# Four layer normalisations per group: applied by ScalarE with a scale and a shift instead of by GpSimd

## The edit

ScalarE now applies each normalisation as one activation (Identity with a scale and a bias per token) for each of the two tiles of a group. GpSimd computes the bias, -mean x rstd, in two 128x1 operations after the root. The steps `m1` and `o1` move from GpSimd's list to ScalarE's, with the waits they had, and the estimated durations given to `schedule` change. Gamma and beta (`m2`, `m3`, `o2`, `o3`) stay on GpSimd.

```diff
--- before.py
+++ after.py
@@ -59,11 +59,11 @@
     row("pt/P", .3, ["sexp/A"])
     row("pt/A", .42, ["pt/P"], ["z/P"])
     row("z/P", 1.4, ["pt/A", "v/A"])
-    row("z/D", 1.0, ["z/P", "ri/D"], ["m1/G"])
-    row("mstat/D", 1.5, ["z/D"], ["m1/G"])
-    row("mroot/G", .85, ["mstat/D"])
-    row("m1/G", 1.5, ["mroot/G"], ["y/P", "hr/G"])
-    row("m2/G", 1.35, ["m1/G"])
+    row("z/D", 1.0, ["z/P", "ri/D"], ["m1/A"])
+    row("mstat/D", 1.5, ["z/D"], ["m1/A"])
+    row("mroot/G", 1.4, ["mstat/D"])
+    row("m1/A", .85, ["mroot/G"], ["y/P", "hr/G"])
+    row("m2/G", 1.35, ["m1/A"])
     row("m3/G", 1.42, ["m2/G"])
     row("hr/G", 1.45, ["m3/G"], ["dn/D"])
     row("y/P", .45, ["m3/G"])
@@ -76,11 +76,11 @@
             ([f"up{q + 2}/D"] if q < 2 else []) + [f"dn{q}/P"])
         row(f"up{q}/D", .78, [f"up{q}/A"] + [p + "/D" for p in prev])
         row(f"dn{q}/P", 1.35, [f"up{q}/D"] + ([f"dn{q - 1}/P"] if q else []))
-    row("dn/D", .72, ["dn3/P", "hr/G"], ["o1/G"])
-    row("ostat/D", 1.5, ["dn/D"], ["o1/G"])
-    row("oroot/G", .85, ["ostat/D"])
-    row("o1/G", 1.5, ["oroot/G"], ["x.1/P", "z.1/D"] if l == 0 else [("res./D", NHS)])
-    row("o2/G", 1.35, ["o1/G"])
+    row("dn/D", .72, ["dn3/P", "hr/G"], ["o1/A"])
+    row("ostat/D", 1.5, ["dn/D"], ["o1/A"])
+    row("oroot/G", 1.4, ["ostat/D"])
+    row("o1/A", .85, ["oroot/G"], ["x.1/P", "z.1/D"] if l == 0 else [("res./D", NHS)])
+    row("o2/G", 1.35, ["o1/A"])
     row("o3/G", 1.42, ["o2/G"])
     return rows
 
@@ -190,7 +190,7 @@
 SHUTS |= {f"{n}/D": n for n in ("gx", "q", "k", "fv0", "fv1", "A0", "A1", "gz", "B0", "B1", "o", "ot")}
 SHUTS |= {"decay/D": "D", "st/A": "st", "gp/A": "gp", "res./D": "w", "mx/A": "mx", "router/D": "rl", "rank/D": "rk"}
 SHUTS |= {"el0/D": "eg0", "em0/D": "eu0", "el1/D": "eg1", "em1/D": "eu1", "ey/D": "ey"}
-ONCE = {"gp/A": ("stage/D",), "B0/D": ("stage/D",), "B1/D": ("stage/D",), "ews/S": ("o1.0/G",), "tab0/D": ("rank/D",)}
+ONCE = {"gp/A": ("stage/D",), "B0/D": ("stage/D",), "B1/D": ("stage/D",), "ews/S": ("o1.0/A",), "tab0/D": ("rank/D",)}
 
 
 def schedule(rows, groups, banks=8):
@@ -326,7 +326,7 @@
         nbias, rsum, rinv = ([sb(f"{n}{l}", [P, G]) for l in range(NL)] for n in ("nbias", "rsum", "rinv"))
 
 
-        NORM = {at: [sb(f"{n}_{at}", [P, G, *d]) for n, d in (("stat", (6,)), ("mv", (2,)), ("vare", ()), ("rstd", ()))]
+        NORM = {at: [sb(f"{n}_{at}", [P, G, *d]) for n, d in (("stat", (6,)), ("mv", (2,)), ("vare", ()), ("rstd", ()), ("shift", ()))]
                 for at in ("m0", "m1", "o0", "o1", "n", "f", "r")}
         minus_half = sb("minus_half", [P, G])
         zmax = sb("zmax", [P, G * HEADS])
@@ -1427,6 +1427,14 @@
                     act.wait_ge(*filled(g, name))
                     act.activation(dst, ps(g, name)[:] if src is None else src, ACT.Copy, **kw).then_inc(free[BANK[name, g]], 1)
 
+                def apply(g, at, src, dst, sem):
+
+                    _, _, _, rstd, shift = NORM[at]
+                    act.wait_ge(rstd_ready[at], 2 * g + 2)
+                    for j in range(G):
+                        i = act.activation(dst[:, j], src[:, j], ACT.Identity, scale=rstd[:, j:j + 1], bias=shift[:, j:j + 1])
+                    i.then_inc(sem, 1)
+
                 def high(g, name, hi, sem):
 
                     act.wait_ge(*filled(g, name))
@@ -1447,6 +1455,18 @@
                     elif stem == "v":
                         past(g - 1, f"z.{l}")
                         take(g, n, flat(VO[l]), scale=IWS)
+                    elif stem == "m1":
+                        if g:
+                            act.wait_ge(*filled(g - 1, f"y.{l}"))
+                            act.wait_ge(hr_ready[l], g)
+                        apply(g, f"m{l}", UM[l], HM[l], mid_step[l])
+                    elif stem == "o1":
+                        if l == 0 and g:
+                            act.wait_ge(*filled(g - 1, "x.1"))
+                            act.wait_ge(*taken(g - 1, "z.1"))
+                        elif l == 1 and g >= NHS:
+                            act.wait_ge(*taken(g - NHS, "w"))
+                        apply(g, f"o{l}", UO[l], (H[1], HS[g % NHS])[l], out_step[l])
                     elif stem == "pt":
                         past(g - 1, f"z.{l}")
                         take(g, n, flat(PT[l]), ps(g, n)[:, 0:G * P])
@@ -1585,14 +1605,6 @@
                     pool.wait_ge(var_ready[at], g + 1)
                     pool.tensor_tensor(NORM[at][3][:], NORM[at][2][:], minus_half[:], ALU.pow).then_inc(rstd_ready[at], 1)
 
-                def apply(g, at, src, dst, sem):
-
-                    _, mv, _, rstd = NORM[at]
-                    pool.wait_ge(rstd_ready[at], g + 1)
-                    for j in range(G):
-                        i = pool.tensor_scalar(dst[:, j], src[:, j], mv[:, j, 0:1], rstd[:, j:j + 1], ALU.subtract, ALU.mult)
-                    i.then_inc(sem, 1)
-
                 def scale(g, dst, l, n, before):
                     pool.wait_ge(before, g + 1)
                     scaled[0] += 1
@@ -1610,12 +1622,13 @@
                             pool.indirect_dma_start(EMB[:, j], None, emb,
                                                     bass.IndirectOffsetOnAxis(idx[:, G * g + j:G * g + j + 1], 0)).then_inc(emb_ready, 16)
                     elif stem in ("mroot", "oroot"):
-                        inverse_root(g, f"{stem[0]}{l}")
-                    elif stem == "m1":
-                        if g:
-                            pool.wait_ge(*filled(g - 1, f"y.{l}"))
-                            pool.wait_ge(hr_ready[l], g)
-                        apply(g, f"m{l}", UM[l], HM[l], mid_step[l])
+                        at = f"{stem[0]}{l}"
+                        inverse_root(g, at)
+                        pool.wait_ge(rstd_ready[at], 2 * g + 1)
+                        for j in range(G):
+                            i = pool.tensor_scalar(NORM[at][4][:, j:j + 1], NORM[at][1][:, j, 0:1], NORM[at][3][:, j:j + 1], -1.0,
+                                                   ALU.mult, ALU.mult)
+                        i.then_inc(rstd_ready[at], 1)
                     elif stem == "m2":
                         scale(g, HM[l], l, 0, mid_step[l])
                     elif stem == "m3":
@@ -1625,13 +1638,6 @@
                             pool.wait_ge(*taken(g - 1, f"dn.{l}"))
                         pool.wait_ge(mid_ready[l], g + 1)
                         pool.tensor_tensor(HR[l], HM[l], bdn[:, l:l + 1].to_broadcast([P, G, D]), ALU.add).then_inc(hr_ready[l], 1)
-                    elif stem == "o1":
-                        if l == 0 and g:
-                            pool.wait_ge(*filled(g - 1, "x.1"))
-                            pool.wait_ge(*taken(g - 1, "z.1"))
-                        elif l == 1 and g >= NHS:
-                            pool.wait_ge(*taken(g - NHS, "w"))
-                        apply(g, f"o{l}", UO[l], (H[1], HS[g % NHS])[l], out_step[l])
                     elif stem == "o2":
                         scale(g, (H[1], HS[g % NHS])[l], l, 2, out_step[l])
                     elif stem == "o3":
@@ -1684,7 +1690,7 @@
 
                 def stats(at, src, eps=EPS):
 
-                    stat, mv, vare, _ = NORM[at]
+                    stat, mv, vare = NORM[at][:3]
                     for j in range(G):
                         i = dve.bn_stats(stat[:, j], src[:, j])
                     link(i)
@@ -1695,7 +1701,7 @@
 
                 def apply(g, at, src, dst, sem):
 
-                    _, mv, _, rstd = NORM[at]
+                    _, mv, _, rstd, _ = NORM[at]
                     dve.wait_ge(rstd_ready[at], g + 1)
                     for j in range(G):
                         i = dve.tensor_scalar(dst[:, j], src[:, j], mv[:, j, 0:1], rstd[:, j:j + 1], ALU.subtract, ALU.mult)
```

## The program it belongs to

```python
def _layer_norm(x, gamma, beta):
    mu = jnp.mean(x, axis=-1, keepdims=True)
    var = jnp.var(x, axis=-1, keepdims=True)
    return gamma * (x - mu) / jnp.sqrt(var + EPS) + beta
...
for l in range(n_layers):
    residual = h
    q = h @ wq[l]
    k = h @ wk[l]
    v = h @ wv[l]
    wei = jnp.einsum('btd,bsd->bts', q, k) * inv_sqrt_d
    wei = jnp.where(causal[None], wei, neg_inf)
    attn = jax.nn.softmax(wei, axis=-1)
    out = jnp.einsum('bts,bsd->btd', attn, v)
    z = out @ wo[l]
    h = _layer_norm(residual + z, ga[l], ba[l])
    m = jax.nn.relu(h @ wup[l] + bup[l]) @ wdown[l] + bdown[l]
    h = _layer_norm(h + m, gm[l], bm[l])
```

## Baseline

| | us |
|---|---|
| time, median of 3 runs (2285.64 to 2286.94) | 2286.23 |
| time of the profiled execution | 2284.49 |
| span of the profiled execution | 2282.4 |
| TensorE busy | 2152.0 (94%) |
| VectorE busy | 1765.2 (77%) |
| GpSimd busy | 1506.6 (66%) |
| ScalarE busy | 1371.3 (60%) |

### Its profile

The page is one execution under the profiler, slowest core; times in us unless marked ns, Lnnn a source line. Parts: engine busy times, 40 slices in busy tenths (PEclk is TensorE's granted clock), DMA queues, the critical chain, the costliest instruction groups (busy, mean ns, idle before and its releaser), DMA issues. The chain is left out here.

```text
span 2282.4 us, 52030 instructions
## 1 busy us (share of the span) xinstructions
PE 2152.0 (94%) x18981; PEld 1894.2 (83%) x18981; DVE 1765.2 (77%) x4217; ACT 1371.3 (60%) x3091; POOL 1506.6 (66%) x1349
## 2 busy tenths in 40 slices
PE   3389999999999999999999999999997999999998
PEld 2278888888888888888888888888786888888887
DVE  3456788888888888888888888889887566665777
ACT  3456676666766666766667766666642455554555
POOL 0277867777767777677777677766412566664776
PEclk9599999999999999999999999999998999999999
DMA  6800011122211123111222111123343655744775
GB/s 178 308 11 10 11 48 66 61 71 87 82 66 61 62 74 103 64 64 61 68 82 89 66 61 61 66 98 126 112 160 132 202 173 172 252 129 112 220 219 185
DMA packets 135867, 243.71 MB, mean 107 GB/s; under 512 B 22848, under 2 KB 63744, under 8 KB 135616
## 3 DMA queue, kind: packets, MB, share of 16 engines
q1 hardware_dynamic: 98736, 157.87, 19.7%
q0 software_dynamic: 32400, 81.06, 12.0%
q10 hardware_dynamic: 4480, 1.46, 0.4%
HBM read 137.55 MB, written 138.15 MB: 121 GB/s over the span
## 5 line engine op out<-in xcount | busy, mean ns | idle before, releaser
L1472 ACT ACTIVATE arena<-bank,bupc 128x256 f32<-128x256 f32 (+1 forms) x1024 | 391.5, 489 | 167.1 <-PE bank L1184 165.2
L1274 PE MATMUL bank<-Wdn,arena 128*128 128x256 f16 x3072 | 369.8, 274 | 1.0 <-DVE arena L1744 1.0
L1184 PE MATMUL bank<-arena,Wup 128*128 128x256 f16 x3072 | 363.0, 273 | 3.8 <-DVE arena L1706 3.8
L1184 PEld LDWEIGHTS bank<-arena,Wup 128*128 128x128 f16 x3072 | 300.0, 98 | 39.2 <-DVE arena L1706 3.1
L1274 PEld LDWEIGHTS bank<-Wdn,arena 128*128 128x128 f16 x3072 | 297.1, 99 | 38.7 <-DVE arena L1744 1.3
L891 PE MATMUL bank<-arena 128*128 128x256 f16 x2760 | 320.3, 273 | 7.6 <-DMA arena<-x_pairs 6.5
L1593 POOL TENSOR_SCALAR arena<-arena,mv_o,rstd_o 128x256 f32<-128x256 f32 x128 | 182.8, 1432 | 210.1 <-issue 200.7
L891 PEld LDWEIGHTS bank<-arena 128*128 128x128 f16 x2760 | 269.0, 98 | 40.8 <-DMA arena<-x_pairs 9.1
L1428 ACT ACTIVATE arena<-bank 128x512 f32<-128x512 f32 (+2 forms) x352 | 196.7, 562 | 101.6 <-PE bank L1184 58.5
L1744 DVE TENSOR_TENSOR arena<-arena 128x512 f16<-128x512 f32 x256 | 185.5, 733 | 49.9 <-ACT arena L1472 48.3
L1654 POOL DMA_INDIRECT xs_by_expert<-arena,cur x128 | 127.5, 996 | 95.0 <-issue 66.7
(11 more groups left out here) (217 smaller groups left out, 4685.6 us busy)
## 6 DMA issues: line engine op xcount, KB each, us to landing
xs_by_expert<-zero SPq DMA_DIRECT2D x32, 2048.0 KB, 7.9
y_by_slot<-arena SPq DMA_DIRECT2D x71, 256.0 KB, 2.3
h_rows<-arena SPq DMA_DIRECT2D x32, 256.0 KB, 2.1
x_pairs<-arena SPq DMA_DIRECT2D x32, 256.0 KB, 2.0
arena<-x_pairs SPq DMA_DIRECT2D x32, 256.0 KB, 4.7
arena<-h_rows SPq DMA_DIRECT2D x32, 256.0 KB, 5.0
out<-arena SPq DMA_DIRECT2D x32, 256.0 KB, 2.8
expert_weights<-arena SPq DMA_DIRECT2D x10, 768.0 KB, 5.1
```

Of the source, the lines that this page charges most:

```text
L1184: i = pe.matmul(dst, lhs, rhs, start=(n == 0), stop=(n == len(pairs) - 1))
L1274: i = pe.matmul(ps(g, n)[:, j * D:(j + 1) * D], xa[:, k, j * P:(j + 1) * P], wa[:, k], start=q + j + k + p == 0, stop=q == 3 and j == G - ...
L1472: i = act.activation(dst[:, m], ps(g, n)[:, m * GT:(m + 1) * GT], ACT.Relu, scale=IWS, bias=bupc[:, l, 2 * q + m:2 * q + m + 1])
```

## Timing with the edit

Change in run time: -0.38%.

The kernel after takes 2276.56 us (median of 15 runs, 2268.18 to 2284.23) beside 2284.82 us for the kernel before (15 runs on the same chips, 2279.41 to 2291.49). The ratio is 0.9962 with a 95% interval of 0.9948 to 0.9977, which makes 8.7 us, give or take 3.3 us; the two medians lie 8.3 us apart. The span of the profiled execution went from 2282.4 to 2275.4 us.

The account below looks back on a forecast made before the run. TensorE was taken to set the time: the steady stretch should stand and the fill shrink by 3 us, with the new order shifting waits either way. Predicted: 2283 us, between 2271 and 2294 us.

Parts of the forecast that it names:

- the steady stretch: Dense part of the kernel, TensorE busy 100.00 of 100 us: it should stand, with ScalarE at about 76%, still below TensorE.
- The load that was to move: Per group of four normalisations: GpSimd sheds about 7.6 us and ScalarE takes on 3.7 us.
- The multiplies: Two tiny GpSimd multiplies after the root: no more than 0.9 us each, likely about 0.4 us.
- ScalarE's pass: Each of the two ScalarE passes of a normalisation: priced at 0.46 us.
- the gain is made in the fill: Start of the pipeline: four chains shorter by up to 0.9 us, 3 to 4 us, taken as 3 us.
- a normalisation's own chain: One normalisation: 3.6 us before, 2.7 us likely or 3.7 us at the bound after, so 0.9 us shorter or level.
- TensorE's waits of 6.3 us: TensorE's waits from 60 to 1640 us ending on GpSimd's last step, 4 cases: the most the fill could win.
- within 0.2% as the likeliest case: Whole kernel: time within 0.2% of before, chance 0.41; faster by over 0.2% had 0.37.
- the order's unknown effect: Static order of all engines, worked out anew from changed durations: can shift TensorE's waits some microseconds either way.
- the way to slower: In-order ScalarE stops at normalisations, delaying evictions: 0.3 us in each of 32 groups, 2296 us; slower by over 0.2%: 0.22.
- Two readings of the old trace: Only the start has idle TensorE, 70 then 10.5 us per 100; 18.3 us of its waits end on a VectorE split.

## Looking back

### Why the prediction was right and where it was off

The kernel got faster by 8.7 us (ratio 0.9962, 0.9948 to 0.9977), because in the fill of the pipeline, up to 300 us, GpSimd reached the step that TensorE was waiting for sooner. This is the adding of beta, GpSimd's last step of a normalisation. In GpSimd's fixed list a pass over the tokens of another group had stood in front of it. Taking that pass away is enough: with ScalarE applying and the old order of all engines kept, the ratio is 0.9952 and TensorE's waits on the beta step between 130 and 300 us fall from 6.3 to 0.3 us; with two passes of the same size put back on GpSimd, whose result nobody reads, it is 1.0025. The new order, the other half of the change, is enough too: with GpSimd still applying, it has 0.9964. For that half the trace shows 2.6 us of gain in the fill, and the cause of the rest is open. With the new order in place, the times don't show that moving the work adds anything (0.9962 for 0.9964).

- **That the steady stretch, where TensorE is always busy, gives nothing: right.** From 300 to 1500 us TensorE did 10681 matmuls before and 10676 after, at full clock, although GpSimd fell from 75 to 57% busy and ScalarE rose from 67 to 75% (76% was said). The load that was to move was put at 7.6 us off GpSimd and 3.7 us onto ScalarE per group; 8.4 and 3.6 us were measured. The multiplies took 0.27 to 0.35 us (0.4 us said), ScalarE's pass 0.60 to 0.66 us (0.46 us said, from a pass with only an accumulated sum beside it). At that length eight passes in a group are 5 us, so the fit of 3.7 and 3.6 us is partly luck: in the records the passes overlap with one another and with their neighbours (two in a row took 1.09 and 1.13 us in the fill).
- **That the gain is made in the fill: right, but its size was the term that was off.** It was put at 3 us; 7.8 us were measured by the matmuls done between 130 and 300 us, 10.0 us by the first scatter of group 0 (the execution's first gather came 0.85 us earlier, with no edit acting yet). Two things were missing in it. The sum counted a normalisation's own chain, 0.9 us shorter, and not the other groups' passes that stand in front of it on GpSimd, which was 93 to 99% busy in several slices of 10 us in the fill: the step behind TensorE's longest wait, the adding of beta for group 1, ended 5.9 us earlier (156.90 us for 162.75), not 0.9. And it took TensorE's waits of 6.3 us as the most that could be won, where the longest of them, 3.58 us, also brought the granted clock down to 0.50 for 6 us, 2.8 us of TensorE's work: 5.0 us of waits and these 2.8 us make the 7.8. With that wait filled with spare matmuls the clock stayed at 1.00 and 2.3 us came back at that place, but the kernel as a whole was no faster.
- **That the time would stay within 0.2% as the likeliest case: it did not.** It follows from that term: 2283 us was said, 2276.56 us was measured, within 2271 to 2294 us. A gain of 3 us was forecast and one of 8 to 9 us measured, so the range holds it by its width, which was there for the order's unknown effect and for the way to slower.
- **That the newly computed order shifts waits "either way": it was a cause of its own.** With the new order alone, and GpSimd still applying, the ratio is 0.9964. It sets the last step of group 1 ahead of the other group's pass, so that the same wait is shortened from 3.58 to 1.43 us, and it takes group 0 sooner as well: its last step ended at 163.65 us for 168.29, and TensorE, whose list now asks for it four steps earlier, waited 2.76 us for it. The two parts don't add up: together they give 0.9962. In the old order the 10.9 us won in the fill are kept to the experts (10.8 us). In the new order 10.0 us shrink to 7.8 us. That loss is seen in the traces of single executions, and its cause was not tested.
- **That ScalarE, stopping at a normalisation, could delay TensorE's operands by 0.3 us in each group, to 2296 us: it didn't.** Of the first 1640 us, TensorE's waits on ScalarE's steps for the groups went from 12.7 to 15.2 us, 13.8 us of these in the first 130 us, and from 130 to 300 us there was none.
- **Two readings of the old trace were off, without changing the sum.** Idle time of TensorE isn't only at the start: from 1600 to 1760 us, where the first stage runs out, it was busy 140.7 of 160 us. And the waits of 18.3 us that were put down to a VectorE split end on the adding of the position embeddings; 18.1 us of them are still there after, all in the first 130 us.

What stays open: where the order alone gets its gain beyond the 2.6 us of the fill (its trace shows 5.3 us, its median 8.5 us), and why the kernel before with its longest such wait filled by spare matmuls is 0.17% slower over all (1.0017, 1.0007 to 1.0027). So that the held clock reaches the end of the kernel isn't shown.

### What to carry to other kernels

When an engine works through a fixed list for several groups at once, read a move of work by what stands in front of the steps that others wait for, in the slices where that engine is full, and not by the length of one chain or by its mean load. A TensorE wait in a part that isn't dense is to be priced with the granted clock of the microseconds behind it, counted only where TensorE works, and what is won there is to be followed to the end. And where a change also alters a computed order, time the order alone and the work alone: here either was enough, and the sum of both was no more than one.

### What the runs showed of the hardware

VectorE's steps with two SBUF inputs got slower or faster by where GpSimd's steps fell, with no work of theirs changed. VectorE's split of x (L1715 before, L1721 after, 128x512) took on average 1.52 us before and 0.81 us after from 600 to 1000 us. A subtraction in the slot attention (L1788 before, L1794 after) went from 1.42 to 0.68 us, and a multiplication there (L1819 before, L1825 after) the other way, from 0.68 to 1.86 us. From VectorE's groups before:

```profile
L1715 DVE TENSOR_TENSOR arena<-arena 128x512 f16<-128x512 f32 x18 | 27.3, 1516 | 2.9 <-ACT arena L1428 2.9
...
L1788 DVE TENSOR_TENSOR arena<-arena 128x512 f32<-128x512 f32 x8 | 11.3, 1415 | 0.0
...
L1819 DVE TENSOR_TENSOR arena<-arena 128x512 f32<-128x512 f32 x9 | 6.1, 681 | 0.0
```

and after:

```profile
L1825 DVE TENSOR_TENSOR arena<-arena 128x512 f32<-128x512 f32 x9 | 16.7, 1858 | 0.0
...
L1721 DVE TENSOR_TENSOR arena<-arena 128x512 f16<-128x512 f32 x17 | 13.8, 813 | 0.0
...
L1794 DVE TENSOR_TENSOR arena<-arena 128x512 f32<-128x512 f32 x8 | 5.4, 675 | 0.0
```

GpSimd has its share: two passes of the same size took 2.42 us at 152.92 us and 3.97 us at 157.38 us in the kernel before; beside the second, VectorE began three steps with two SBUF inputs from 157.33 us on. The Trainium skill, "SBUF — State Buffer", section "Who interferes with whom", has a VectorE instruction with two SBUF inputs and a GpSimd instruction that reads SBUF lock each other out for a whole instruction. These rows agree with it in kind: the long cases are 0.7 to 1.7 us above the usual 0.68 us (the longest of L1715 took 2.39 us), where GpSimd's own steps are 0.7 to 1.5 us long. In sum VectorE's busy time fell by 28 us (1765.2 to 1737.2), which no run connects with the time of the kernel, as the steady stretch kept its pace.
